# First attention: the bias beyond the table moves into the even maxima's matmul, with a new row layout of queries, keys and differences

## The edit

Queries, keys and differences of the first attention get new rows. The difference matmul now uses rows 0 to 64 of the queries, and the even matmul rows 64 on, in which the 6 gate rows (with the keys' `far_rows`) now lie. The even matmul is cut at the column `split` where the table ends: columns up to it use rows 64 to 112, columns beyond it rows 64 to 121, which bring in the far bias. The third bias matmul is gone. A blank 16 rows of the keys are zero. The shift rows of the queries are set to zero with every group's load (3 rows), and the score matmuls use 115 or 121 rows where they had 99 or 105.

```diff
-GT_ROW = SH_ROW + 3
+QROWS = ((0, 0), (D, 1), (2 * D, 0), (3 * D, 2), (4 * D, 0), (5 * D, 1), (6 * D, 0))
+KROWS = ((0, 2), (D, 1), (3 * D, 0), (4 * D, 0), (5 * D, 0), (6 * D, 1))
+DROWS = ((0, 0), (D, 0), (2 * D, 1))
+BLANK_ROW = 2 * D
+EVEN_ROW = 4 * D
+WIDE_SH_ROW = 7 * D
+GT_ROW = WIDE_SH_ROW + 3
 K_NEAR = GT_ROW
 K_FAR = GT_ROW + 6
-EVEN_ROWS = 4 * D
-COPY_ROW = K_FAR
-K_ODD = COPY_ROW + D
...
+                pool.memset(first_group[1][BLANK_ROW:BLANK_ROW + D], 0.0).then_inc(s_ones, 1)
...
-                    for slot in range(6):
-                        rows = slice(slot * D, (slot + 1) * D)
-                        sp.dma_start(QA[at][rows], qrows[QSLOT[slot]]).then_inc(s_ld[at], 16)
-                        sp.dma_start(KA[at][rows], krows[KSLOT[slot]]).then_inc(s_ld[at], 16)
...
+                        for row, part in QROWS:
+                            sp.dma_start(QA[at][row:row + D], qrows[part]).then_inc(s_ld[at], 16)
+                        for row, part in KROWS:
+                            sp.dma_start(KA[at][row:row + D], krows[part]).then_inc(s_ld[at], 16)
+                    sp.dma_start(QA[at][shift_row:shift_row + 3],
+                                 rows01[:, 0:1].to_broadcast([3, G, N])).then_inc(s_ld[at], 16)
...
-                        sp.dma_start(QA[at][COPY_ROW:COPY_ROW + D], qrows[0]).then_inc(s_ld[at], 16)
...
+                    pool.wait_ge(s_dgb, NT)
+                    for n in range(1, SETS):
+                        pool.memset(KA[n][BLANK_ROW:BLANK_ROW + D], 0.0).then_inc(s_blank, 1)
+                        pool.wait_ge(s_blank, n)
...
-                    if c1 < N and not odd:
-                        pe.matmul(bank[:, c1 // 2:], DGB[:, i, g, :],
-                                  tabsb[:, head, NEAR:NEAR + 1].to_broadcast([P, (N - c1) // 2]),
-                                  start=False, stop=True, skip_group_check=True)
...
-                    pe.matmul(pair_banks(n, u)[1], QA[at][EVEN_ROWS:K_ODD, g, i * P:(i + 1) * P],
-                              DA[at][EVEN_ROWS:K_ODD, g, :], start=False, stop=True,
+                    pe.matmul(pair_banks(n, u)[1], QA[at][0:EVEN_ROW, g, i * P:(i + 1) * P],
+                              DA[at][:, g, :], start=False, stop=True,
...
-                    pe.matmul(even, QA[at][0:EVEN_ROWS, g, i * P:(i + 1) * P], KA[at][0:EVEN_ROWS, g, 0::2],
-                              start=False, stop=True, skip_group_check=True).then_inc(s_max_mm, 1)
+                    split = min(N, P * (i + 1) + BEFORE)
+                    for c0, c1, rows in ((0, split, WIDE_SH_ROW), (split, N, K_FAR)):
+                        if c0 < c1:
+                            x = pe.matmul(even[:, c0 // 2:c1 // 2], QA[at][EVEN_ROW:rows, g, i * P:(i + 1) * P],
+                                          KA[at][EVEN_ROW:rows, g, c0:c1:2], start=False, stop=True, skip_group_check=True)
+                    x.then_inc(s_max_mm, 1)
```

More of the change, by code:

```diff
@@ L158, in build_kernel @@
             v1 = first.enter_context(nc.sbuf_tensor("values", [P, B, NT, H, VS], F32))
-            first_group = (first.enter_context(nc.sbuf_tensor("first_queries", [K_ODD, G, N], BF16)),
+            first_group = (first.enter_context(nc.sbuf_tensor("first_queries", [K_FAR, G, N], BF16)),
                            first.enter_context(nc.sbuf_tensor("first_keys", [K_FAR, G, N], BF16)),
                            life.enter_context(nc.semaphore("first_group_in")),
-                           first.enter_context(nc.sbuf_tensor("first_differences", [P, G, N // 2], BF16)))
+                           first.enter_context(nc.sbuf_tensor("first_differences", [EVEN_ROW, G, N // 2], BF16)))
             qkv_left = front_a(nc, a, residual.start, ident, identb, eps, qw, rs, tabs, tabsb, skew, far_rows, rs_row,
@@ L431, in load_first_group @@
                     sp.wait_ge(s_far_out, 16)
-                    sp.wait_ge(s_ones, 3)
+                    sp.wait_ge(s_ones, 4)
                     qrows = q1[0, :, 0:G * D, :].rearrange("s (h d) n -> s d h n", h=G)
                     krows = k1[0, :, 0:G * D, :].rearrange("s (h d) n -> s d h n", h=G)
-                    for slot in range(6):
-                        rows = slice(slot * D, (slot + 1) * D)
-                        sp.dma_start(queries[rows], qrows[QSLOT[slot]]).then_inc(landed, 16)
-                        sp.dma_start(keys[rows], krows[KSLOT[slot]]).then_inc(landed, 16)
-                    sp.dma_start(queries[COPY_ROW:COPY_ROW + D], qrows[0]).then_inc(landed, 16)
+                    for row, part in QROWS:
+                        sp.dma_start(queries[row:row + D], qrows[part]).then_inc(landed, 16)
+                    for row, part in KROWS:
+                        sp.dma_start(keys[row:row + D], krows[part]).then_inc(landed, 16)
                     drows = kd1[0, :, 0:G * D, :].rearrange("s (h d) n -> s d h n", h=G)
-                    for row, part in ((EVEN_ROWS, 0), (EVEN_ROWS + D, 0), (COPY_ROW, 1)):
+                    for row, part in DROWS:
                         sp.dma_start(differences[row:row + D], drows[part]).then_inc(landed, 16)
                     for rows, dst in ((0, queries), (1, keys)):
-                        sp.dma_start(dst[SH_ROW:SH_ROW + 3],
+                        sp.dma_start(dst[WIDE_SH_ROW:WIDE_SH_ROW + 3],
                                      shared.rows01[:, rows:rows + 1].to_broadcast([3, G, N])).then_inc(landed, 16)
@@ L511, in _ @@
                 pool.memset(shared.rows01[:, 1], 1.0).then_inc(s_ones, 1)
-                pool.memset(first_group[3][SH_ROW:], 0.0).then_inc(s_ones, 1)
-                pool.wait_ge(s_ones, 3)
+                pool.memset(first_group[3][BLANK_ROW:], 0.0).then_inc(s_ones, 1)
+                pool.memset(first_group[1][BLANK_ROW:BLANK_ROW + D], 0.0).then_inc(s_ones, 1)
+                pool.wait_ge(s_ones, 4)
                 def key_differences(b, m):
@@ L876, in attend @@
     KG = 1 if causal else G
+    shift_row = SH_ROW if causal else WIDE_SH_ROW
     K0 = SH_ROW + 3
@@ L887, in attend @@
         prob = sb("prob", [P, 2, G, N], F32)
-        QA = [early[0] if n == 0 else sb(f"QA{n}", [K0 if causal else K_ODD, G, N], BF16) for n in range(SETS)]
+        QA = [early[0] if n == 0 else sb(f"QA{n}", [KT, G, N], BF16) for n in range(SETS)]
         KA = [early[1] if n == 0 else sb(f"KA{n}", [KT, KG, N], BF16) for n in range(SETS)]
         if not causal:
-            DA = [early[3] if n == 0 else sb(f"DA{n}", [P, G, N // 2], BF16) for n in range(SETS)]
+            DA = [early[3] if n == 0 else sb(f"DA{n}", [EVEN_ROW, G, N // 2], BF16) for n in range(SETS)]
             above = sb("above", [P, 2, N // 2], F32)
@@ L922, in attend @@
         s_zero = None if causal else sem("difference_rows_cleared")
+        s_blank = None if causal else sem("key_rows_cleared")
         s_diff = None if causal else sem("odd_less_even_ready")
@@ L957, in attend @@
         FIRST_BANKS = 8
-        loads = 13 if causal else 18
-        early_loads = loads + (1 if causal else 2)
+        loads = 13 if causal else 19
+        early_loads = loads + 1
         last = B * HG
@@ L1136, in load @@
                     qrows = q[b, :, hg * G * D:(hg + 1) * G * D, :].rearrange("s (h d) n -> s d h n", h=G)
-                    for slot in range(6):
-                        rows = slice(slot * D, (slot + 1) * D)
-                        sp.dma_start(QA[at][rows], qrows[QSLOT[slot]]).then_inc(s_ld[at], 16)
-                        sp.dma_start(KA[at][rows], krows[KSLOT[slot]]).then_inc(s_ld[at], 16)
                     if causal:
-                        sp.dma_start(QA[at][SH_ROW:SH_ROW + 3],
-                                     rows01[:, 0:1].to_broadcast([3, G, N])).then_inc(s_ld[at], 16)
-                    else:
+                        for slot in range(6):
+                            rows = slice(slot * D, (slot + 1) * D)
+                            sp.dma_start(QA[at][rows], qrows[QSLOT[slot]]).then_inc(s_ld[at], 16)
+                            sp.dma_start(KA[at][rows], krows[KSLOT[slot]]).then_inc(s_ld[at], 16)
+                    else:
+                        for row, part in QROWS:
+                            sp.dma_start(QA[at][row:row + D], qrows[part]).then_inc(s_ld[at], 16)
+                        for row, part in KROWS:
+                            sp.dma_start(KA[at][row:row + D], krows[part]).then_inc(s_ld[at], 16)
+                    sp.dma_start(QA[at][shift_row:shift_row + 3],
+                                 rows01[:, 0:1].to_broadcast([3, G, N])).then_inc(s_ld[at], 16)
+                    if not causal:
                         sp.dma_start(QA[at][GT_ROW:GT_ROW + 6], g1[b, :, hg * G:(hg + 1) * G, :]).then_inc(s_ld[at], 16)
                         sp.dma_start(KA[at][GT_ROW:GT_ROW + 6], far_rows[:, hg * G:(hg + 1) * G, :]).then_inc(s_ld[at], 16)
-                        sp.dma_start(QA[at][COPY_ROW:COPY_ROW + D], qrows[0]).then_inc(s_ld[at], 16)
```

(15 more changed lines are left out.)

## The program it belongs to

```python
x = x + attn_a(layernorm(x))      # the first attention: 16 heads of 16, N = 1024
x = x + ffn(layernorm(x))         # int8-rounded matmul
x = x + attn_b(layernorm(x))      # causal, 16 heads on 4 key heads
x = x + ffn(layernorm(x))

# attn_a
rel = key - query                 # 80 buckets, saturated from |rel| = 179 on
pos_bias = rel_embed[buckets(rel)]
gate_out = gate_a * (gate_b * gru_const - 1.0) + 2.0      # per head and query row
scores = q @ k.T * scale + gate_out * pos_bias
out = softmax(scores) @ v
```

## Where the time went without the edit

| | us |
|---|---|
| median of 3 runs | 1032.94 |
| lowest and highest | 1030.56, 1033.26 |
| span of the profiled execution (slowest core, 6) | 1028.3 |
| spans of all cores | 1018.1 to 1028.3 |
| TensorE busy | 877.3 (85%) |
| VectorE busy | 741.2 (72%) |
| ScalarE busy | 641.5 (62%) |
| GpSimd busy | 439.8 (43%) |

### Its profile

The page is one execution under the profiler, slowest core; times in us unless marked ns, Lnnn a source line. Parts: engine busy times, 40 slices in busy tenths (PEclk is TensorE's granted clock), DMA queues, the critical chain, the costliest instruction groups (busy, mean ns, idle before and its releaser), DMA issues. The chain is left out here.

```text
span 1028.3 us, 19911 instructions; the slowest of 8 cores (1018.1 to 1028.3 us)
## 1 busy us (share of the span) xinstructions
PE 877.3 (85%) x7356; PEld 381.6 (37%) x7356; DVE 741.2 (72%) x1652; ACT 641.5 (62%) x817; POOL 439.8 (43%) x467
## 2 busy tenths in 40 slices
PE   2974989999999999999988567586999999998862
PEld 1552323333433333333322344242444444443441
DVE  4644878787887878787855596748878878773196
ACT  2345768888888888888877223332666656667511
POOL 6235547576766767675667300146111111222100
PEclk9887989999999999999999868675999999999876
DMA  7399864494757374553050420521433413302021
GB/s 166 31 238 207 148 105 76 84 138 95 108 109 112 57 109 64 94 75 61 11 131 3 137 78 0 135 62 58 63 53 86 89 33 52 53 15 60 13 80 47
DMA packets 69301, 85.71 MB, mean 83 GB/s; under 512 B 22787, under 2 KB 42163, under 8 KB 68980
## 3 DMA queue, kind: packets, MB, share of 16 engines
q1 hardware_dynamic: 65044, 80.77, 41.3%
q10 hardware_dynamic: 3664, 3.41, 1.1%
q0 software_dynamic: 496, 0.26, 0.1%
HBM read 61.62 MB, written 21.77 MB: 81 GB/s over the span
## 5 line engine op out<-in xcount | busy, mean ns | idle before, releaser
L1284 POOL TENSOR_TENSOR Anear<-Agates,tabs 128x484 f32<-128x484 f32 (+2 forms) x256 | 240.7, 941 | 148.3 <-DVE Asc L1451 144.3
L1346 ACT ACTIVATE Aprob<-Asc 128x1024 f32<-128x1024 f32 x256 | 260.9, 1019 | 13.0 <-DVE Asc L1451 11.6
L1451 DVE TENSOR_TENSOR Asc<-Asc,Anear 128x484 f32<-128x484 f32 (+2 forms) x256 | 155.8, 609 | 84.4 <-PE Asc L1520 83.0
L1381 DVE TENSOR_REDUCE Cmx<-Cmp 128x1 f32<-128x512 f32 (+3 forms) x276 | 173.5, 659 | 45.8 <-PE Cmp L1598 31.3
L1346 ACT ACTIVATE Cprob<-Csc 128x1024 f32<-128x1024 f32 (+4 forms) x176 | 149.9, 871 | 82.9 <-PE Csc L1512 82.3
L1323 ACT ACTIVATE Aabove<-Amp 128x512 f32<-128x512 f32 x230 | 137.5, 598 | 62.7 <-PE Amp L1551 55.0
L1377 DVE CUSTOM_DVE_ANT_0 Aabove<-Amp,Aabove 128x512 f32<-128x512 f32 x230 | 158.1, 688 | 12.8 <-PE Amp L1566 11.2
L1639 PE MATMUL Aop<-Aprob,values 128*17 128x256 f32 x2048 | 159.7, 385 | 6.5 <-ACT Aprob L1346 6.1
L1256 POOL TENSOR_SCALAR_AFFINE_SELECT Cprob<-Cprob 128x512 f32<-128x512 f32 x64 | 40.6, 635 | 203.3 <-ACT Cprob L1346 203.2
L1530 PE MATMUL Amp<-tabsb,item 128*128 128x242 bf16 (+2 forms) x460 | 100.8, 263 | 17.0 <-POOL item L1264 14.0
L1520 PE MATMUL Asc<-AQA,AKA 99*128 99x512 bf16 (+9 forms) x440 | 97.4, 325 | 2.2 <-ACT Aprob L1346 1.9
(11 more groups left out here) (267 smaller groups left out, 1263.0 us busy)
## 6 DMA issues: line engine op xcount, KB each, us to landing
Agates<-gate SPq DMA_DIRECT2D x16, 1024.0 KB, 8.3
AQA<-q SPq DMA_DIRECT2D x35, 128.0 KB
o<-group_out SPq DMA_DIRECT2D x64, 64.0 KB, 2.1
item<-o SPq DMA_DIRECT2D x4, 1024.0 KB, 5.7
tabs<-skew SPq DMA_DIRECT2D x32, 121.0 KB, 8.2
AKA<-k SPq DMA_DIRECT2D x30, 128.0 KB
CQA<-q SPq DMA_DIRECT2D x30, 128.0 KB
q<-parts SPq DMA_DIRECT2D x4, 768.0 KB, 9.0
```

What stands on the lines that cost most here:

```text
L1284: pool.tensor_tensor(near[:, u % 2, 0:hi - lo], gates[:, g, lo:hi], tabs[:, hg * G + g, place], ALU.mult).then_inc(s_prod, 1)
L1346: act.activation(prob[:, j % 2, heads[0]:heads[-1] + 1, lo:], score_view(u, heads, lo), ACT.Exp).then_inc(s_exp, 1)
L1381: vec.reduce_max(mx[:, n % 2, lo // BANK, heads[0]:heads[-1] + 1, i], max_bank(n, u)[:, 0:len(heads) * (hi - lo)].rearrange("p (g c) -> p ...
L1451: vec.tensor_tensor(sc[:, u % 2, lo:hi], sc[:, u % 2, lo:hi], near[:, u % 2, 0:hi - lo], ALU.add).then_inc(s_near, 1)
```

## On the chip

Run time went down by 1.0%.

The kernel with the change takes 1021.96 us (median of 4 runs, 1019.77 to 1022.68), against 1032.18 us before (median of 4 runs as well): ratio 0.9897, 95% interval 0.987 to 0.9923, some 10 us faster. The forecast was 1041 us and slower. The time lies inside the stated range, but on the faster side, for which the forecast had given 1017 us.

A forecast was written before the change was run, and what follows sets the result against it. TensorE was taken to bound the kernel where the change acts: 16 us removed against 25 us added, net 9 us, taken as 8 us slower, giving 1041 us, range 1018 to 1057.

The forecast's parts named there:

- Extra transfers and clears: First attention's group loads: one more query/key transfer per group and three blank-row clears, claimed off the path, loaded ahead.
- The step that failed: Cut even matmul: second part waits for the first, difference matmul begins only with the second; 25 us added over 32 heads.
- the sentence on the other side: Cut pair: difference matmul overtakes, runs beside both even parts; only the removal counts, 1017 us; faster by over 0.3%: 0.27.
- the 16 us of removed columns: Third bias matmul, first six row blocks: 1,194 columns a head removed at 0.418 ns each, 16 us over 32 heads.
- the first group on the slow side: First group, with less dense matmuls, may not show its eighth of the 9 us net loss, so 8 us.

## Afterwards

### Why the prediction was wrong

**The main cause of the measured outcome.** The third bias matmul's columns left a stream of TensorE work that had no gaps, and cutting the even matmul in two cost next to nothing in exchange. The kernel before with only that matmul taken out took 0.9918 (0.9881 to 0.9955) of its time, and the steady part of the first attention (first exponential to last difference matmul) fell from 373.4 to 363.3 us; the full change gives 0.9897 (0.987 to 0.9923) and 363.1 us. The new layout alone left the time at 1.0002 (0.9967 to 1.0037).

**What held.** TensorE bounds this stage (it was busy 269 of 270 us in its middle), and a column costs 0.418 ns at the full clock. The pair, the even and the difference matmul that start together, comes once in each unit of 128 query rows of a head. The step from one pair to the next shrank by 0.152 us where 359 columns went away (0.150 by that price), and by 0.121, 0.095, 0.068, 0.043 and 0.020 us where 295, 231, 167, 103 and 39 did (0.123, 0.097, 0.070, 0.043, 0.016), in the units that wait for nothing else. Extra transfers and clears lay off the path, as said: the layout alone changed nothing.

**The step that failed.** The forecast was 1041 us, some 8 us slower. It held that the second even part waits for the first, since both use the same rows of the array. That part is right: the second part started 0.08 us after the first where the first had 153 columns, and 0.22 us after it where it had 473. But it also held that "the difference matmul, issued behind it," would "begin only with the second", and charged 1,878 columns a head, 25 us, for that. The trace shows the difference matmul at 300.59 us, 0.01 us after the first part (300.58) and 0.07 us before the second (300.66), though the second stands ahead of it in the program. So it was in all 192 such units of each core, 1,536 in all. The sums behind the pair begin 0.32 us after the difference matmul at every cut from 153 to 473 columns, in the units that wait for nothing else. With the cut and the third bias both in place the steady part was 374.3 us, against 373.4 with the layout alone: the price of the cut is 0.9 us, not 25.

The forecast stood on TensorE starting its matmuls strictly in program order. This is also what the Trainium skill says, in "TensorE: Matmul & The Clock Gate", section "The mechanism" (Part 3): "MATMULs are pc-monotone in start AND end — strict FIFO, no reordering." By that rule the second part would have started before the difference matmul; this case's trace differs, by 0.07 us in the unit shown, and the measurement decides. The Trainium skill's page "TensorEngine Tiling (Array Packing)", section "Key Properties", says that tiles operate independently and can run matmuls in parallel; with that the trace agrees (0.01 us between the starts of the first part and the difference matmul).

**What the sentence on the other side got right, and its size.** That the time, 1021.96 us, lies inside the stated range of 1018 to 1057 us owes to the range's width, not to the mechanism of the forecast. The sentence on the other side named the overtaking and put 1017 us on it, by counting all the 16 us of removed columns; 10.2 came. Two terms of that 16 were too large:

- The opening (first difference matmul to first exponential) holds 30 of the 192 removed matmuls: the first group's 24 and six of the second's. They are worth 2.8 us by the price above, and gave nothing: 39.2 us before, 39.3 after. The prediction had allowed for the first group on the slow side, not here. The granted clock, told of below, is the likely reason.
- The steady part holds the other 162, worth 13.1 us, and gave 10.3. In one unit in four the sums of a new key block begin, and they now wait for an exponential: the step of such a unit comes down to 1.70 us only (from 1.74 in the second row block, and not at all from the fifth on), while its neighbours fall to 1.65. ScalarE's Relu and exponential stand between the difference matmul and those sums. With the difference matmul put ahead of the even parts the Relu started 0.423 us after it instead of 0.464, that step fell to 1.65 us, and the steady part to 361.6 us.

The traces show where the rest went. A group of 32 units took 55.41 us before and 53.84 after (medians over the cores, third to seventh group), so 1.57 us came of the 2.00 of its columns. The units that wait for an exponential kept back 0.29 us. Two more units, in which TensorE waits for VectorE's maximum, kept back 0.10 and 0.04 us (the step of the one fell by 0.05 us instead of 0.15, that of the other grew by 0.04), and they did so with either order of the matmuls. No run took VectorE's part away.

ScalarE's waits for the difference matmul between 160 and 500 us (core 6) show the same from the other end. The figures are total us, times and the longest. Before:

```profile
ACT Aabove L1323 <- PE Amp L1551: 41.0, 177, 0.5
```

And after:

```profile
ACT Aabove L1334 <- PE Amp L1558: 18.0, 75, 0.4
```

ScalarE's slack is more than halved, so the next column taken from TensorE can be expected to bring less; no run tested that.

### What to carry to other kernels

Before charging a matmul for standing behind another, look at which rows of the array each uses. Here a matmul on free rows did not wait behind one that had to wait, so cutting its neighbour in two cost 0.9 us in 374. Work out what a removal is worth from its columns, then ask which wait comes next: ScalarE's chain took back part of the gain at every fourth unit. And when whole times are noisy at the size of the question, cut out a stage that one engine bounds by its first and last starts: here it told 373.4 from 374.3 us, where the whole times could not.

### What the runs showed of the hardware

Matmuls on disjoint rows of the array can start out of program order. In all 1,536 units (192 on each of the eight cores) whose even matmul was cut, the difference matmul (rows 0 to 64) started before the second even part (rows 64 to 121), which stands ahead of it in the program, by 0.07 to 0.37 us. In the kernel with the cut and the third bias it was again all 1,536.

Not expected either: in the opening, TensorE's granted clock was lower in the kernels that had lost the third bias matmul. The rows show the mean granted clock over 100 to 145 us as the third figure from the end; the columns before it are the busy times of PE, PEld, DVE, ACT and POOL. Core 0 and core 6, before:

```profile
core 0: us, PE busy (x) PEld busy (x) DVE busy (x) ACT busy (x) POOL busy (x), PEclk, DMA share, GB/s
100.00:145.00 45.00, 38.22 (x209) 13.42 (x210) 34.33 (x97) 27.17 (x44) 20.53 (x22) 0.81 0.72 124
...
core 6: us, PE busy (x) PEld busy (x) DVE busy (x) ACT busy (x) POOL busy (x), PEclk, DMA share, GB/s
100.00:145.00 45.00, 37.56 (x203) 13.10 (x203) 33.91 (x96) 26.37 (x44) 20.08 (x21) 0.80 0.72 125
```

And after:

```profile
core 0: us, PE busy (x) PEld busy (x) DVE busy (x) ACT busy (x) POOL busy (x), PEclk, DMA share, GB/s
100.00:145.00 45.00, 38.48 (x223) 11.53 (x223) 35.05 (x100) 29.30 (x48) 27.06 (x24) 0.76 0.74 136
...
core 6: us, PE busy (x) PEld busy (x) DVE busy (x) ACT busy (x) POOL busy (x), PEclk, DMA share, GB/s
100.00:145.00 45.00, 39.51 (x195) 10.71 (x196) 32.58 (x91) 24.27 (x41) 25.33 (x22) 0.59 0.58 103
```

Averaged over the eight cores it was 0.82, 0.81 and 0.81 in the three kernels that have the third bias matmul (before, layout alone, cut with third bias) and 0.70, 0.71 and 0.74 in the three without it (the change, removal alone, difference first).

In every trace the clock stands at its 1.2 GHz level when the opening begins, and rises to 2.4 GHz some microseconds later. With the third bias matmul it rose 4.9 to 6.0 us after the first difference matmul, and the opening took 39.1 to 39.6 us. Without it the clock rose later on every core, and the length of the opening follows the rise:

| clock rose, us after the first difference matmul | cores | opening us |
|---|---|---|
| 6.2 | 1 | 37.8 |
| 8.4 to 8.9 | 5 | 38.3 to 38.5 |
| 11.8 to 12.0 | 15 | 39.2 to 39.4 |
| 15.2 | 1 | 40.2 |
| 25.7 and 25.8 | 2 | 42.9 and 43.0 |

The last row is cores 6 and 5 of the change's profile, and core 6 was the slowest core of that execution. The one core whose clock rose about as early as with the third bias, in the kernel with the difference matmul first, took 37.8 us, some 1.5 us less than those. These rows fit the reading that the removal did shorten the opening, and that the later rise of the clock took this back. No run held the clock fixed, so this is not shown by an experiment, and each kernel was profiled in one execution only.
